# Second-layer expert biases: written into the product banks by VectorE instead of a matmul of router weights with biases

**Trace summary.** One profiled execution on the slowest core, in us unless ns is written; L12 is line 12 of the kernel. 1 busy time (PEld: TensorE's weight loads), 2 busy tenths in 40 slices (PEclk: granted clock), 3 DMA queues, 4 the chain that ended last, 5 costly groups with the idle time before them and its releaser, 6 DMA issues.

```text
span 114.6 us, 2414 instructions
## 1 busy us (share of the span) xinstructions
PE 107.6 (94%) x836; PEld 88.4 (77%) x836; DVE 74.9 (65%) x260; ACT 74.1 (65%) x157; POOL 29.1 (25%) x42
## 2 busy tenths in 40 slices
PE   5867999799999999999999999999999999999991
PEld 2434757467666667767799999999899999999991
DVE  5887799884376793258959577959966455662231
ACT  1437999575799588586897576556446565655630
POOL 5438970373041240040235047202000000000000
PEclk9999999976999999999999999999999999999999
DMA  2888893500500230600000000000000100000001
GB/s 45 230 285 215 176 373 137 170 21 23 163 3 0 84 108 0 181 5 6 0 0 0 0 6 3 0 0 0 6 0 3 46 6 0 0 0 0 0 6 46
DMA packets 8953, 6.71 MB, mean 59 GB/s; under 512 B 1046, under 2 KB 7374, under 8 KB 8942
## 3 DMA queue, kind: packets, MB, share of 16 engines
q1 hardware_dynamic: 7838, 5.96, 16.6%
q0 software_dynamic: 160, 0.14, 1.7%
q10 hardware_dynamic: 944, 0.46, 1.4%
HBM read 6.20 MB, written 0.26 MB: 56 GB/s over the span
## 4 chain that ended last, share of the span: by engine, by line
PE 83%; DVE 6%; DMA 3%; ACT 2%; issue 1%; SPq 1%; POOL 1%; DVEq 0%; ACTq 0%
PE bank L582 23%; PE bank L568 8%; PE bank L440 7%; PE bank L570 7%; PE bank L569 7%; PE bank L477 6%; PE bank L480 6%; PE bank L495 6%; DMA cols<-in_L_gnn_E_dram 3%; DVE junk L909 3%; PE bank L419 2%; PE bank L709 2%; PE bank L552 1%; PE bank L380 1%; PE bank L395 1%
## 5 line engine op out<-in xcount | busy, mean ns | idle before, releaser
L817 ACT ACTIVATE PT<-bank,cols 128x256 f32<-128x256 f32 x64 | 30.1, 476 | 19.0 <-PE bank L570 19.0
L582 PE MATMUL bank<-w_sb,PT 128*128 128x128 f32 x240 | 36.5, 275 | 0.0
L582 PEld LDWEIGHTS bank<-w_sb,PT 128*128 128x128 f32 x240 | 31.8, 191 | 0.0
L909 DVE CUSTOM_DVE_ANT_0 junk<-bank,maskb 128x512 bf16<-128x512 f32 x32 | 21.7, 690 | 7.0 <-PE bank L440 6.9
L568 PE MATMUL bank<-xe_part,w_part 128*128 128x256 f32 x64 | 23.3, 364 | 0.0
L768 ACT ACTIVATE PT<-bank 128x512 f32<-128x512 f32 x32 | 18.1, 595 | 4.5 <-PE bank L480 4.0
L1028 DVE SCALAR_TENSOR_TENSOR acc<-bank,wexp,acc 128x128 f32<-128x128 f32 x32 | 9.8, 345 | 14.8 <-PE bank L582 14.0
L480 PE MATMUL bank<-QA,KA 66*128 66x256 f32 x64 | 19.0, 390 | 0.0
L570 PE MATMUL bank<-xe_part,w_part 128*128 128x256 f32 x64 | 18.0, 282 | 0.0
L569 PE MATMUL bank<-xe_part,w_part 128*128 128x256 f32 x64 | 18.0, 282 | 0.0
L322 POOL TENSOR_TENSOR w_part<-w_sb,w_part 128x512 fp32r<-128x512 f32 x8 | 10.3, 1293 | 21.8 <-ACT w_part L776 21.8
(11 more groups left out here) (139 smaller groups left out, 135.4 us busy)
## 6 DMA issues: line engine op xcount, KB each, us to landing
w_sb<-in_L_ffn_W_dram SPq DMA_DIRECT2D x16, 256.0 KB, 5.1
adj_sb<-in_adj_dram SPq DMA_DIRECT2D x2, 512.0 KB, 5.6
hn_sb<-in_L_gnn_h_neigh_dram ACTq DMA_DIRECT2D x1, 256.0 KB, 3.9
x_sb<-in_x_dram SPq DMA_DIRECT2D x1, 128.0 KB, 3.1
x_sb<-in_x_dram ACTq DMA_DIRECT2D x1, 128.0 KB, 4.0
out_dram<-acc SPq DMA_DIRECT2D x1, 128.0 KB, 1.8
out_dram<-acc SPq DMA_DIRECT2D x2, 64.0 KB, 1.5
bv_bc<-in_L_gnn_bv_dram POOLq DMA_DIRECT2D x1, 64.0 KB, 4.1
```

The lines of the kernel that those rows point to most:

```text
L582: last = pe.matmul(bank[S_BANK[m % 2]][:, t * P:(t + 1) * P], hid[:, n % NH_RING, t * P:(t + 1) * P], w2_sb[:, e, c, :], start=(c == 0 and ...
L817: act.activation(hid[:, n % NH_RING, :], bank[X_BANK[(NU * NX_U + n) % len(X_BANK)]][:, 0:TOK], ACT.Gelu, bias=cols[:, C_B1 + n % HALF_E:C ...
L909: dve.tensor_tensor_reduce(out=junk[:, n % 2, :], in0=bank[S_BANK[n % 2]][:], in1=maskb[:, unit[u][0] * HT + t, :], scale=1.0, scalar=-3e3 ...
```

**Timings so far.**

- time, median of 3 runs: 116.31 us (115.42 to 116.66)
- the profiled execution's own time: 116.45 us
- its span in the profile: 114.6 us
- TensorE (PE) busy: 107.6 us, 94%
- VectorE (DVE) busy: 74.9 us, 65%
- ScalarE (ACT) busy: 74.1 us, 65%
- GpSimd (POOL) busy: 29.1 us, 25%
- mean granted TensorE clock: 0.985
- share of TensorE in the chain that ended last: 83%

**Task.**

```python
logits = xt @ Wr + br
top_p, top_idx = jax.lax.top_k(softmax(logits), 2)
weights = top_p / top_p.sum(axis=-1, keepdims=True)
xe = xn[None] * ln_g[:, None] + ln_b[:, None]              # 8 experts, 512 tokens, 128
h = gelu(einsum('end,edh->enh', xe, W1) + b1[:, None])
y = einsum('enh,ehd->end', h, W2) + b2[:, None]
out = x + (weights[:, :, None] * take_along_axis(y_tok, top_idx)).sum(axis=1)
```

**Modification.** The load of `b2` as an 8x128 tile is replaced by one that puts all eight rows on every partition (512 KB in the tile that held the first half of the adjacency). VectorE copies the bias of an expert into the bank of its product, for m = 1 to 15 (`seed_bias`), and TensorE adds the products to it without clearing the bank; its first product of a pair waits for that copy (`y_seeded`) where it waited for the add of two pairs before (`y_used`). For m = 0 the biases enter through the start of the sum (`start_sum`), made once by VectorE from `b2` and the router weights. The second half starts its sum from `x2` as it is. The transposes of the router weights, ScalarE's copies of them and the products with `b2` are gone. Semaphores and the declaration of `wexpT` are left out of the diff.

```diff
@@ -90,7 +90,7 @@
         bo_bc = sb("bo_bc", [P, D], F32)
         br_bc = sb("br_bc", [P, NE], F32)
         wr_sb = sb("wr_sb", [P, NE], F32)
-        b2_sb = sb("b2_sb", [NE, D], F32)
+        b2_bc = adj_sb[:, 0:HT, :].bitcast(F32).rearrange("p t (a d) -> p (t a) d", d=D)
         w1_sb = sb("w1_sb", [P, NE, F], F32)
         w2_sb = sb("w2_sb", [P, NE, FC, D], F32)
 
...
@@ -251,6 +251,9 @@
                     for e in (2 * u, 2 * u + 1):
                         sp.dma_start(w2_sb[:, e, :, :], W2[e].rearrange("(c p) d -> p c d", p=P)).then_inc(in_w2[e], 16)
 
+            sp.wait_ge(maskb_ready, HT)
+            sp.dma_start(adj_sb[:, 0:HT, :].bitcast(F32).rearrange("p t n -> p (t n)"), b2.rearrange("e d -> (e d)").partition_broadcast(P)).then_inc(in_b2, 16)
+
             sp.wait_ge(y_used, NE)
             sp.dma_start(out[0:TOK, :].rearrange("(t p) d -> p t d", p=P), acc[:, (NE - 1) % 2, 0:HT, :]).then_inc(stored, 16)
             for t in range(HT, NT):
...
@@ -297,7 +300,6 @@
             pool.dma_start(bo_bc[:], bo.partition_broadcast(P)).then_inc(in_bias_bc, 16)
             pool.dma_start(br_bc[:], br.partition_broadcast(P)).then_inc(in_bias_bc, 16)
             pool.dma_start(wr_sb[:], Wr).then_inc(in_router, 16)
-            pool.dma_start(b2_sb[:], b2).then_inc(in_router, 16)
             pool.wait_ge(xn1_ready, 2)
             step(pool.memset(Va[:], 0.0))
             pool.memset(Va[:, :, :, DH:DH + 1], 1.0).then_inc(va_const_ready, 1)
...
@@ -530,29 +532,13 @@
                 misc_uses.append((xn2T_ready, half + 1))
 
             def route(half):
-                pe.wait_ge(in_router, 32)
+                pe.wait_ge(in_router, 16)
                 misc_free()
                 for t in range(HT):
                     last = pe.matmul(bank[MISC][:, t * NE:(t + 1) * NE], xn2T[:, half, t * P:(t + 1) * P], wr_sb[:],
                                      start=True, stop=True)
                 last.then_inc(logits_done, 1)
                 misc_uses.append((logits_used, half + 1))
-
-            def transpose_weights(half):
-                pe.wait_ge(wexp_ready, half + 1)
-                misc_free()
-                for t in range(HT):
-                    last = pe.transpose(bank[MISC][0:NE, t * P:(t + 1) * P], wexp[:, half * HT + t, :], ident[:])
-                last.then_inc(wexpT_done, 1)
-                misc_uses.append((wexpT_ready, half + 1))
-
-            def output_bias(half):
-                misc_free()
-                for t in range(HT):
-                    last = pe.matmul(bank[MISC][:, t * P:(t + 1) * P], wexpT[:, half, t * P:(t + 1) * P], b2_sb[:],
-                                     start=True, stop=True)
-                last.then_inc(b2_done, 1)
-                misc_uses.append((acc0_ready, half + 1))
 
             def hidden(n):
                 half, e, c = n // HALF_E, n % HALF_E // FC, n % FC
...
@@ -571,16 +557,17 @@
 
             def expert_out(n):
                 e, c, m = n % HALF_E // FC, n % FC, n // FC
-                if n < FC:
-                    pe.wait_ge(s_used, NU * NS_U)
                 if c == 0:
                     pe.wait_ge(in_w2[e], 16)
-                    if m >= 2:
-                        pe.wait_ge(y_used, m - 1)
+                    if m == 0:
+                        pe.wait_ge(nmaxT_ready, len(maxima_of))
+                        pe.wait_ge(s_used, NU * NS_U)
+                    else:
+                        pe.wait_ge(y_seeded, m)
                 pe.wait_ge(hid_ready, n + 1)
                 for t in range(HT):
                     last = pe.matmul(bank[S_BANK[m % 2]][:, t * P:(t + 1) * P], hid[:, n % NH_RING, t * P:(t + 1) * P],
-                                     w2_sb[:, e, c, :], start=(c == 0 and t == 0), stop=(c == FC - 1 and t == HT - 1),
+                                     w2_sb[:, e, c, :], start=(m == 0 and c == 0 and t == 0), stop=(c == FC - 1 and t == HT - 1),
                                      skip_group_check=True)
                 last.then_inc(f2_done, 1)
 
...
@@ -683,10 +670,6 @@
                     transpose_output(2)
                 if n == 5:
                     transpose_output(3)
-                if n == 7:
-                    transpose_weights(0)
-                if n == 9:
-                    output_bias(0)
                 if n == 12:
                     transpose_normalised(1)
                 if n == 14:
...
@@ -695,19 +678,15 @@
                     transpose_xn2(1)
                 if n == 22:
                     route(1)
-                if n == 27:
-                    transpose_weights(1)
-                if n == 29:
-                    output_bias(1)
-
-
-            pe.wait_ge(y_used, LAST - 1)
+
+
+            pe.wait_ge(y_seeded, LAST)
             for t in range(HT):
                 for c in range(FC):
                     n = NHALF * HALF_E - FC + c
                     pe.wait_ge(hid_ready, n + 1)
                     last = pe.matmul(bank[LAST_BANK[t]][:, 0:P], hid[:, n % NH_RING, t * P:(t + 1) * P],
-                                     w2_sb[:, NE - 1, c, :], start=(c == 0), stop=(c == FC - 1))
+                                     w2_sb[:, NE - 1, c, :], start=False, stop=(c == FC - 1), skip_group_check=True)
                 last.then_inc(last_done, 1)
 
         @block.scalar
...
@@ -820,14 +799,10 @@
                     output(NU - 1)
                 if n % FC == 2 and n < FC * NE // 2:
                     w1_rounded(NE // 2 + n // FC)
-                if n == 7:
-                    from_misc(wexpT_done, wexpT[:, 0, :], wexpT_ready, 0, NE)
                 if n == 12:
                     from_misc(onatT_done, o_natT[:, 1, :], onatT_ready, 1)
                 if n == 20:
                     from_misc(xn2T_done, xn2T[:, 1, :], xn2T_ready, 1)
-                if n == 27:
-                    from_misc(wexpT_done, wexpT[:, 1, :], wexpT_ready, 1, NE)
 
         @block.vector
         def _(dve):
...
@@ -992,13 +967,6 @@
                 step(last)
                 dve.tensor_tensor(wexp[:, ts, :], wfirst[:, ts, :], wsecond[:, ts, :], ALU.add).then_inc(wexp_ready, 1)
 
-            def start_sum(half):
-                ts = slice(half * HT, (half + 1) * HT)
-                dve.wait_ge(b2_done, half + 1)
-                dve.tensor_tensor(acc[:, 1, ts, :], bank[MISC][:, 0:TOK].rearrange("p (t d) -> p t d", d=D), x2[:, ts, :],
-                                  ALU.add).then_inc(acc0_ready, 1)
-                dve.wait_ge(acc0_ready, half + 1)
-
             def expert_in(m):
                 half, e = m // NE, m % NE
                 if e == 0:
...
@@ -1012,6 +980,27 @@
                 step(dve.tensor_copy(xe_part[:, z, 0, :], xe[:, z, :]))
                 dve.tensor_tensor(xe_part[:, z, 1, :], xe[:, z, :], xe_part[:, z, 0, :].bitcast(F32), ALU.subtract).then_inc(xe_ready, 1)
 
+            def start_sum():
+                dve.wait_ge(in_b2, 16)
+                dve.wait_ge(wexp_ready, 1)
+                for t in range(HT):
+                    last = dve.scalar_tensor_tensor(out=acc[:, 1, t, :], in0=b2_bc[:, 0, :], scalar=wexp[:, t, 0:1],
+                                                    in1=x2[:, t, :], op0=ALU.mult, op1=ALU.add)
+                last.then_inc(acc0_ready, 1)
+
+            def seed_bias(m):
+                e = m % NE
+                if m == 1:
+                    dve.wait_ge(in_b2, 16)
+                if m == LAST:
+                    dve.wait_ge(o_ready, NU)
+                    for k in range(HT):
+                        last = dve.tensor_copy(product(m, k), b2_bc[:, e, :])
+                else:
+                    last = dve.tensor_copy(bank[S_BANK[m % 2]][:, 0:TOK].rearrange("p (t d) -> p t d", t=HT),
+                                           b2_bc[:, e, :].unsqueeze(1).broadcast_to([P, HT, D]))
+                last.then_inc(y_seeded, 1)
+
             def product(m, k):
                 return bank[LAST_BANK[k]][:, 0:P] if m == LAST else bank[S_BANK[m % 2]][:, k * P:(k + 1) * P]
 
...
@@ -1019,6 +1008,8 @@
                 half, e = m // NE, m % NE
                 if e == 0:
                     dve.wait_ge(wexp_ready, half + 1)
+                    if half == 0:
+                        dve.wait_ge(acc0_ready, 1)
                 if m < LAST:
                     dve.wait_ge(f2_done, FC * (m + 1))
                 for k in range(HT):
...
@@ -1026,7 +1017,8 @@
                     if m == LAST:
                         dve.wait_ge(last_done, k + 1)
                     last = dve.scalar_tensor_tensor(out=acc[:, e % 2, t, :], in0=product(m, k),
-                                                    scalar=wexp[:, t, e:e + 1], in1=acc[:, 1 - e % 2, t, :],
+                                                    scalar=wexp[:, t, e:e + 1],
+                                                    in1=x2[:, t, :] if m == NE else acc[:, 1 - e % 2, t, :],
                                                     op0=ALU.mult, op1=ALU.add)
```

(13 more changed lines are left out.)

**After the run.** Run time went up by 2.2%.

| | before | changed |
|---|---|---|
| time, median | 116.48 us (115.42 to 116.95, 4 runs) | 117.91 us (117.76 to 119.24, 4 runs) |
| the profiled execution's own time | 116.45 us | 117.90 us |
| its span | 114.6 us | 116.1 us |
| TensorE busy | 107.6 us | 106.7 us |
| VectorE busy | 74.9 us | 78.9 us |

The changed kernel is slower: ratio 1.0215, 95% interval 1.0164 to 1.0265. The ratios in this document are those on record, which compare fast executions only and can lie away from the ratio of two medians, here 1.0123; so the account goes by the trace and by executions at a like clock. The page of the changed kernel: the span, each engine's busy time, and the rows of 40 slices for TensorE, VectorE and the granted clock.

A forecast was written before the change was run, and what follows sets the result against it. TensorE was taken to bound the expert stage. A loss of 1.34 us at expert 1 less a gain of 0.40 us at expert 6 made it 0.94 us slower: 117.2 us, range 115.9 to 118.4.

The forecast's parts named there:

- TensorE bounds the stage: Expert stage: TensorE goes through the 64 hidden blocks at 0.81 us each and sets the stage's time.
- The two bias products: Bias passes between hidden blocks, once per half: removing them saves 0.82 us twice, all of it on the path.
- The transposes: Ahead of the bias passes: put at 0.3 us in the first half, hidden behind VectorE in the second.
- The first wait: First product of expert 1 waits for VectorE's copy: TensorE 2.16 us later, 1.34 us lost after the removed 0.82.
- The second wait: First product of expert 6 waits 0.42 us for its copy; 0.82 us of bias passes go: net gain 0.40 us.
- The sum of the waits: Whole kernel: 1.34 us lost at expert 1 less 0.40 us gained at expert 6, 0.94 us slower.
- side condition: Ends at 118.3 us if copies into a bank cost 0.6 us or more each and idle TensorE returns at lower clock.

**Why the prediction was right on the waits and wrong on the size.**

The main cause of the measured loss is one wait. TensorE stood idle for 2.0 us at the first product of expert 1, for a copy that VectorE made behind its fourth expert input (the prediction calls it the third) and the start of the sum. In all four executions of the first measurement the granted clock was 0.985 or less, and in the profiled one it fell to 0.50 right behind this wait and the blocks there took 1.59 us more. With that copy alone made earlier, the kernel took 113.98 us against 115.40 us before it: it turned a loss into a gain, with every copy still in place.

- **TensorE bounds the stage, and the removed work is on the path: right.** The two bias products were put at 0.82 us each, and the steps gave exactly that. The transposes gave 0.22 us in the first half (put at 0.3) and 0.54 us in the second, which the longer wait there took up again. With both late copies moved ahead, the stage was 2.43 us shorter than before: 2.40 us were removed.
- **The first wait: right.** The prediction let the first product of expert 1 wait for its copy, which put TensorE 2.16 us later, and had 1.34 us lost once the bias product behind it was gone. Counted from the first hidden block, that product came 1.97 us later. In an execution at full clock, the four steps from one hidden block to the next around it took 0.81 + 3.06 + 0.81 + 0.80 = 5.48 us against 4.27 us before, 1.21 us lost. The subtraction stayed long as assumed (1.50 us), and the copy took 0.41 to 0.43 us (estimated 0.42). The traces tie this length to GpSimd. The subtraction takes 0.43 us when GpSimd is idle; in the changed kernel it took 1.50 us when it began 0.05 us behind GpSimd's subtraction of 1.27 us and ended 0.28 us behind its end. In the kernel before, the next one also met GpSimd and took 1.38 us, where in the changed kernel it met none and took 0.43 us. No run moved GpSimd's work. The Trainium skill, "SBUF — State Buffer", section "Who interferes with whom", has the second SBUF input of a VectorE instruction come through a port pair shared with GpSimd, which one of the two holds for a whole instruction while the other is blocked. By that rule the trace agrees: VectorE ended 0.28 us behind GpSimd both times.
- **The second wait: right.** The first product of expert 6 waits for its copy behind the router and an add, and the bias product behind it is gone. The three steps there took 3.76 us before and 0.80 + 1.78 + 0.81 = 3.39 us after: a gain of 0.37 us where 0.40 was forecast.
- **The sum of the waits: right within 0.15 us.** 0.94 us was forecast. The stage at full clock was 0.79 us longer; whole executions at full clock were 116.02 us (four) against 115.46 us (32 of the kernel before), 0.56 us.
- **What failed: the sum ended there, with the clock behind the idle TensorE at nothing.** "It ends beyond 1% slower, at 118.3 us, if copies into a bank cost 0.6 us or more each and the idle TensorE comes back at a lower clock" made the clock a side condition tied to slow copies. The copies cost 0.43 us, and the clock fell all the same. Behind the wait three blocks took 1.50, 1.49 and 1.00 us instead of 0.80 each. This term, 1.59 us in the profiled execution, was left out of the predicted 117.2 us. Changed executions with a clock of 0.985 took 117.83 us (median of ten), 1.81 us above those at 1.0. With the empty wait 16 of 20 executions had a low clock, and two of three profiles showed it right behind the wait; on one chip, side by side, it was 10 of 12 against 3 of 17 of the kernel before. With the wait filled by eight matmuls of zeros it was 5 of 15, and neither of two profiles showed it behind the wait, where the blocks ran at 0.80 us. The Trainium skill, "TensorE: Matmul & The Clock Gate", Part 1, says that "the default state is throttled, and activity releases the throttle"; by that rule the kernels with a filled and an empty wait agree in direction (5 of 15 and 16 of 20), though side by side, at 3 of 7 and 10 of 12, the gap can be chance.
- **What was missed in the kernel before.** Its profile had a clock of 0.61 and 0.54 at 24 to 28 us. I read 116.3 us as its plain time, though that one stretch made it about 1.2 us longer (116.69 us against 115.46 us at full clock, 8 and 32 executions; the profiled one starts its hidden blocks 1.06 us later than a changed one at full clock). So the measured difference of 1.43 us sets changed executions that all had a low clock against executions of which three of four, by their times of 116.31 to 116.95 us, seem to have had one too (a clock is known for the profiled one alone). That the total came out only 0.7 us above the forecast is in part luck: the 1.2 us of the early stretch stood in the time that the forecast started from, and the changed profile did not have it. Against a kernel before at full clock the change costs 0.56 us where the clock holds and 2.4 us where it falls (117.83 - 115.46), by medians over several chips.

The other explanation, that copies and the adding onto written banks are slow in themselves, is out: with both late copies moved, the kernel took 113.10 us, and every step behind the two places was what it was in a kernel without copies, 0.80 us in the whole second half. What stays open is why the low clock follows in most executions and not in all, and how much idle time it takes: at 1.5 us of idle time one of ten executions had it, but in one set on one chip, where the kernel before had it in 6 of 13; no other length was tried.

**What to carry to other kernels.**

When a cheap copy becomes the release of the bounding engine, look at where it stands in the order of its own engine, not at its 0.43 us: here 0.43 us of work, queued behind 2.7 us of other work (59.89 to 62.61 us), cost up to 3.8 us (2.25 for the wait and 1.59 for the clock), and moving one line made the same change a gain of 1.4 us. Count an idle gap of TensorE in a busy stage twice, once as a wait and once, with a chance, as the return at half the clock. And read the clock row of the baseline before taking its time as the reference.

**What was not expected of the hardware.**

- An idle time of 2.0 us within a stage that is otherwise full was followed by a granted clock of 0.50 at 64 to 66 us in two of three profiles; 16 of 20 executions with that gap were below 0.99. At 1.5 us it was 1 of 10.
- With 8 matmuls of zeros in 1.90 us of the same wait, the clock was 1.00 behind it in both profiles.
- The kernel before has a low clock in some executions (9 of 41 below 0.99) and none in others, at a price of 1.2 us, without any change to the program. Its profile shows the low stretch at 24 to 28 us.
- A matmul that adds onto a bank that VectorE has written costs what one that clears it costs: steps of 0.80 us in both cases.
- VectorE's subtraction of two 128x256 tiles took 1.50 us where it began 0.05 us behind a subtraction of GpSimd, and 0.43 us otherwise.
